# First-layer products of a mixture of experts: split fp32r over 128 rows, or plain fp32 on two row tiles

## The chip, the cores and the metric

One Trainium2 chip, all 8 NeuronCores, the same program on each. The batch of 64 images is split over the cores, 8 images a core; no data passes between cores. The time is that of the slowest core, in microseconds (us) on the device. The engines of a core are TensorE (PE; its weight loads are shown as PEld), VectorE (DVE), ScalarE (ACT), GpSimd (POOL) and the queue of SyncE (SP), which issues every DMA.

## The reference

A two-layer vision tower on 224 x 224 images: 196 tokens of 64 channels an image. In short, with `ln` a layer norm without weights:

```python
h = patches(x) @ W.T + b                                   # 768 -> 64
h = h + multi_query_attention(ln(h))                       # 8 heads of 64, softmax over 196 tokens
g = ln(h); s = g @ Wg.T + bg                               # gate: 8 experts, the best 2, softmax of their scores
h = h + sum_e combine[e] * (relu(g @ W1[e].T + b1[e]) @ W2[e].T + b2[e])      # 64 -> 256 -> 64
y = ln(h); fx = y + linear_attention(ln1(y)); h = h + fx + gelu(ln2(fx) @ m1 + mb1) @ m2 + mb2
z = ln(h); w = z @ wr + br                                 # router: the 97 tokens of largest w
h = h + z + where(selected, (gelu(z @ f1 + fb1) @ f2 + fb2) * w, 0)
```

Everything is fp32. The choice of the two experts and of the 97 tokens compares scores, so the products ahead of a comparison must be close to fp32.

## The kernel before

A core holds its 8 images as 4 pairs, j = 0 to 3. Tokens lie as 98 partitions x 4 groups (`CH`, `G`); the transposed form is 64 channels x 392 tokens (`PAIR`), and one PSUM bank holds 392 fp32 columns. Each engine runs one list of steps written out by hand, `for step, *at in (...)`, in which a step is a small function called with its pair; an engine runs its list in order, and semaphores (`S[...]`) tie the lists together. SyncE has such a list for its DMAs. All orders were laid out ahead; nothing is decided at run time.

The stages, by time in the profile: loading and the first pair's tokens (0 to 40 us), attention of the 4 pairs (to 128), experts of the 4 pairs with layer 1 of the first pairs between them (to 200), and the last part of layer 1 (to the end).

**Split products.** A product that needs more than fp32r carries is made of parts. ScalarE copies the transposed input out of PSUM, rounded to fp32r, into partitions 0 to 63 of `x_in[j]` (`hi_part`, L984). VectorE then writes what the rounding lost into partitions 64 to 127 (`lo_part`, L1282, shown under L1172): 'the residual' below. Weights are held twice over the 128 partitions, as `hi` and `lo`, and `mm2` makes two fp32r matmuls of 128 rows into one bank:

```python
mm(o, hi, x, start=True, stop=False)
return mm(o, lo, x, start=False, stop=True)
```

VectorE makes the two parts of each weight once (`split`): those of the experts' first layer in two halves during the attention of pair 1 (`split_w1`, L1187 and L1190). This form is used for the gate (`gate_mm`), the experts' first layer (`ff1`), the key and query product (`l1_k`), the two MLPs of layer 1 (`l2_in`, `l3_in`) and the router (`l3_w`).

**Experts.** `ff1(j, u)` makes hidden chunks q = 2u and 2u + 1 of 16. Chunk q goes to one of three banks in turn, and TensorE waits until `relu_done` says that chunk q - 3 has been read by ScalarE's `relu` (L1051). `ff2(j, ep)` makes the second layer of two experts as four fp32 matmuls of 64 columns of weights, two at a time side by side. `weigh` (VectorE, L1359) multiplies by the gate weights, which reach it spread over partitions by a DMA through DRAM (`write_comb`, `spread_comb`); `out_proj`, the last product of the attention, reads `ctx_r`, also through DRAM.

**Other fp32 products.** Plain fp32 matmuls are two records each in the trace. `g_mm` of the attention has two fp32 products of 64 rows, 128 columns of weights and 392 columns, one on partitions 0 to 63, one on 64 to 127.

**Layer 1.** `ln_apply` (L1276) writes a normalised pair in four instructions; `turn_l1`, `turn_l2`, `turn_l3` transpose it on TensorE; the part that follows is chosen by `chain[j]`, one bank a pair (pairs 2 and 3 have two more for their MLPs, `MLP_BANKS`). `rank_tokens(j)` (L1447) counts on VectorE, in four instructions, how many router weights exceed each token's. The power -0.5 of each norm is GpSimd's (`rstd_pow`, L434). `idle` and its likes are matmuls whose result is not used.

Of the kernel before, what the change touches and what calls it, by code (L numbers as in the profile page):

```python
# [25 lines left out]
C = 64  # L26
# [23 lines left out]
LN = {"a": 1, "m": 1, "3": 1, "4": 1, "5": 1, "6": 1}  # L50
# [58 lines left out]
def vit_tower(nc, a, out):  # L109

    NP = a["x"].shape[0]
    with ExitStack() as ctx:
# [43 lines left out]
        f1_hi, f1_lo = sb("f1_hi", [128, 256], F32R), sb("f1_lo", [128, 256], F32R)  # L156
        m1_bias = sb("m1_bias", [128, 2])
# [70 lines left out]
        x_in = per_pair("x_in", [128, PAIR], F32R)  # L228


        w1_done = K["w1"].rearrange("p q n -> p (q n)")
        y_n = [w1_done[0:CH, G * C * j:G * C * (j + 1)].rearrange("p (g c) -> p g c", g=G) for j in range(NP)]
# [65 lines left out]
        W_SPLITS = 14  # L298
# [51 lines left out]
        def _(sp):  # L350
# [57 lines left out]
            for step, *at in (  # L408
                    (write_v, 0), (next_x, 2), (read_v, 0, 0), (write_ctx, 0, 0), (write_v, 1), (read_v, 1, 0),
                    (read_v, 0, 1), (write_ctx, 0, 1), (next_x, 3), (write_ctx, 0, 3), (read_v, 1, 1),  # L410
                    (write_ctx, 0, 2), (read_ctx, 0, 1), (write_ctx, 1, 0), (write_v, 2), (write_ctx, 1, 1),
                    (read_v, 2, 0), (read_ctx, 1, 0), (read_v, 2, 1), (write_ctx, 1, 2), (read_ctx, 0, 0),
                    (write_ctx, 1, 3), (write_v, 3), (write_ctx, 2, 0), (read_ctx, 1, 1), (read_v, 3, 0),
                    (write_ctx, 2, 1), (write_ctx, 2, 2), (write_ctx, 2, 3), (read_v, 3, 1), (write_ctx, 3, 0),
                    (read_ctx, 2, 0), (read_ctx, 2, 1), (write_ctx, 3, 2), (write_ctx, 3, 1), (read_ctx, 3, 0),
                    (write_ctx, 3, 3), (write_comb, 0), (read_ctx, 3, 1), (spread_comb, 0), (write_comb, 1),
                    (spread_comb, 1), (write_comb, 2), (spread_comb, 2), (write_comb, 3), (spread_comb, 3),
                    (store_out, 0), (store_out, 1), (store_out, 2), (store_out, 3),
            ):
                step(*at)  # L420
# [3 lines left out]
        def _(pool):  # L424
# [16 lines left out]
            def norm_apply(j, n):  # L441
# [8 lines left out]
                tt(y_n[j][:, :, :], centred[:, :, :], scale, ALU.mult).then_inc(S["ln_m"], 1)  # L450
# [45 lines left out]
            for step, *at in (  # L496
# [16 lines left out]
        def _(pe):  # L513
# [76 lines left out]
            def h0_turn(j):  # L590
# [5 lines left out]
                last.then_inc(S["h0_ready"], 1)  # L596

# [137 lines left out]
            def gate_mm(j):  # L735
# [17 lines left out]
            def ff1(j, u):  # L753

                for q in (2 * u, 2 * u + 1):
                    if j == 0 and q == 0:
                        pe.wait_ge(S["w_split"], W_SPLITS)
# [3 lines left out]
                    if q == 0:  # L761
                        pe.wait_ge(S["xm_split"], j + 1)
# [5 lines left out]
                    mm2(ff1_bank(j, q)[:, 0:PAIR], w1_hi[:, q, :], w1_lo[:, q, :], x_in[j][:, :]).then_inc(S["ff1_ready"], 1)  # L768
# [918 lines left out]
```

## Time and profile before

| what | value |
|---|---|
| runs | 248.22 and 248.99 us, median 248.6 |
| profiled execution | 248.32 us; its slowest core spans 246.5 us |
| spans of the 8 cores | 239.3 to 246.5 us |
| busy on the slowest core | PE 229.5 us (93%), DVE 184.2 (75%), ACT 149.1 (60%), POOL 61.9 (25%) |
| chain that ended last | PE 68% of the span, DVE 18%, DMA 5% |

A busy PE has a matmul in flight, which does not tell that the next could not have begun earlier; so the starts of successive matmuls are what a step costs. In a timeline row the first number is the start, the second the length until the last of the row's instructions ends, and what stands in brackets is the idle time ahead of it with what ended it. "x4" are four instructions in one row. Shapes are partitions x elements; for a matmul, rows x columns of weights, then what streams.

### The profile page before, as it was taken

How to read it: one execution, taken by the hardware profiler on the slowest of the kernel's cores; microseconds unless marked ns; L12 is line 12 of the kernel's file. 1: busy time of each engine (PE TensorE's matmuls, PEld its weight loads, DVE VectorE, ACT ScalarE, POOL GpSimd, SP SyncE). 2: the span in 40 equal slices, each digit the busy share in tenths (PEclk: the TensorE clock that was granted, in tenths of full speed). 3: DMA queues.
4: the chain of work that ended last, by engine and by line, in shares of the span. 5: the costliest groups of instructions: out<-in, count | busy, mean ns of one | idle time of the engine just before them, and what ended most of it. 6: DMA issues, size and time to landing. Idle time of an engine off the chain costs nothing.

```text
span 246.5 us, 5708 instructions; the slowest of 8 cores (239.3 to 246.5 us)
## 1 busy us (share of the span) xinstructions
PE 229.5 (93%) x2032; PEld 162.8 (66%) x2032; DVE 184.2 (75%) x628; ACT 149.1 (60%) x459; POOL 61.9 (25%) x92
## 2 busy tenths in 40 slices
PE   7989989999999999999989899999999997999972
PEld 4676665666666666656657556686676686878751
DVE  1052189889999977999894428679988989859884
ACT  2002299587969677987518366784785761785650
POOL 6010010001000100000341063633356445306353
PEclk9985599999999999999999999999999998879998
DMA  6998500225241344124144441140140000000011
GB/s 148 303 320 267 161 0 5 59 55 184 73 117 45 92 129 109 35 69 136 51 147 109 94 101 34 24 109 5 33 99 3 1 0 3 0 0 0 4 33 34
DMA packets 12540, 19.67 MB, mean 80 GB/s; under 512 B 2456, under 2 KB 9792, under 8 KB 11872
## 3 DMA queue, kind: packets, MB, share of 16 engines
q1 hardware_dynamic: 12512, 19.31, 28.0%
q8 instruction: 16, 0.26, 0.5%
q14 instruction: 12, 0.10, 0.1%
HBM read 15.25 MB, written 4.06 MB: 78 GB/s over the span
## 4 chain that ended last, share of the span: by engine, by line
PE 68%; DVE 18%; DMA 5%; issue 3%; POOL 2%; ACT 2%; SPq 1%; POOLq 0%; DVEq 0%; ACTq 0%
PE bank L519 54%; DMA pack_late<-in_late_dram 5%; PE bank L652 4%; PE bank L679 3%; DVE prob_t L1447 3%; PE bank L602 3%; PE bank L654 2%; DVE x_in L1172 2%; DVE pack_experts L1276 2%; POOL rstd L434 1%; DVE nmax L1292 1%; DVE st L1252 1%; DVE ql L1172 1%; DVE ctx_sb L1172 1%; ACT prob L998 1%
## 5 line engine op out<-in xcount | busy, mean ns | idle before, releaser
L998 ACT ACTIVATE prob<-bank,nmax 98x196 f32<-98x196 f32 x128 | 52.9, 431 | 15.5 <-DVE nmax L1292 13.3
L1051 ACT ACTIVATE hid<-bank,pack_late 128x392 f32<-128x392 f32 x64 | 34.2, 580 | 16.2 <-PE bank L519 16.1
L1292 DVE TENSOR_REDUCE nmax<-bank 98x2 f32<-98x392 f32 x64 | 33.9, 554 | 6.4 <-PE bank L519 5.9
L519 PE MATMUL bank<-x_a,g_sb 64*98 64x196 f32 x256 | 29.8, 351 | 0.4 <-ACT prob L998 0.3
L998 ACT ACTIVATION_READ_ACCUMULATOR prob<-bank,nmax 98x1 f32 x128 | 27.4, 214 | 0.0
L519 PE MATMUL bank<-x_in,w_hi 128*128 128x392 f32 x64 | 24.5, 382 | 0.7 <-DVE ctx_sb L1172 0.7
L519 PE MATMUL bank<-prob_t,v_tok 98*64 98x392 f32 x128 | 24.6, 504 | 0.5 <-issue 0.5
L519 PE MATMUL bank<-hid,pack_experts 128*64 128x392 f32 x128 | 23.9, 503 | 0.0
L519 PEld LDWEIGHTS bank<-x_a,g_sb 64*98 64x98 f32 x256 | 20.2, 168 | 5.4 <-issue 5.0
L1302 DVE COPY prob_t<-bank 98x512 f32<-98x512 f32 x32 | 21.7, 678 | 2.2 <-PE bank L652 2.0
L434 POOL TENSOR_TENSOR rstd_a<-ve_a,pack_attn 98x4 f32<-98x4 f32 x4 | 4.0, 1012 | 73.1 <-DVE ve_a L1258 73.1
L652 PEld LDWEIGHTS bank<-pack_tok,prob 64*98 64x98 f32 x256 | 17.2, 124 | 7.8 <-ACT prob L998 3.9
L519 PE MATMUL bank<-x_in,w_lo 128*128 128x392 f32 x64 | 21.7, 340 | 0.0
L652 PE MATMUL bank<-pack_tok,prob 64*98 64x64 f32 x256 | 20.2, 218 | 0.4 <-ACT prob L998 0.4
L654 PE MATMUL bank<-pack_tok,prob 34*98 34x34 f32 x256 | 17.9, 212 | 0.0
L434 POOL TENSOR_TENSOR rstd<-ve,pack_attn 98x4 f32<-98x4 f32 x12 | 12.3, 1027 | 19.3 <-DVE ve L1258 19.0
L519 PEld LDWEIGHTS bank<-x_in,w_hi 128*128 128x128 f32 x64 | 12.1, 188 | 6.6 <-ACT hid L1051 3.4
L463 POOL TENSOR_TENSOR prob<-prob 128x392 f32<-128x392 f32 x11 | 11.2, 1023 | 19.7 <-DVE prob L1359 19.6
L434 POOL TENSOR_TENSOR rstd_m<-ve_m,pack_attn 98x4 f32<-98x4 f32 x4 | 4.2, 1038 | 47.8 <-DVE ve_m L1258 47.8
L654 PEld LDWEIGHTS bank<-pack_tok,prob 34*98 34x98 f32 x256 | 15.9, 125 | 0.0
L1008 ACT ACTIVATE prob_t<-bank 98x272 f32<-98x272 f32 x32 | 12.9, 405 | 4.1 <-PE bank L654 3.8
L519 PEld LDWEIGHTS bank<-prob_t,v_tok 98*64 98x64 f32 x128 | 8.0, 136 | 10.0 <-issue 9.3
(190 smaller groups left out, 490.7 us busy)
## 6 DMA issues: line engine op xcount, KB each, us to landing
x_px<-in_x_dram SPq DMA_DIRECT2D x3, 1176.0 KB, 8.1
ctx_scratch<-ctx_sb SPq DMA_DIRECT2D x16, 196.0 KB
ctx_r<-ctx_scratch SPq DMA_DIRECT2D x8, 392.0 KB, 3.7
x_px<-comb_scratch SPq DMA_DIRECT2D x4, 392.0 KB, 6.1
g_sb<-comb_scratch SPq DMA_DIRECT2D x4, 392.0 KB, 5.1
pack_experts<-in_experts_dram SPq DMA_DIRECT2D x1, 1536.0 KB, 18.9
pack_late<-in_late_dram SPq DMA_DIRECT2D x1, 1277.5 KB, 12.2
x_px<-in_x_dram SPq DMA_DIRECT2D x1, 784.0 KB, 6.5
```

The source lines that it names most:

```text
L434: nc.gpsimd.tensor_tensor(rstd[n][j][:, :], ve[n][j][:, :], half[:, :], ALU.pow).then_inc(S[f"pow_{n}"], 1)
L463: nc.gpsimd.tensor_tensor(prod[j % 2][:, 0, :], prod[j % 2][:, 0, :], prod[j % 2][:, ep, :], ALU.add).then_inc(S["prod_sum"], 1)
L519: return nc.tensor.matmul(o, l, r, start=start, stop=stop)
L602: last = nc.tensor.transpose(o[0:wide, g_cols(g)], y[:, g, 0:wide], ident[0:CH, 0:CH])
L652: upper = nc.tensor.transpose(bank[1][0:CH, k * UP:(k + 1) * UP], p[0:UP, 4 * hh + q, cols], ident[0:UP, 0:UP])
L654: lower = nc.tensor.transpose(bank[6][0:CH, k * DOWN:(k + 1) * DOWN], p[UP:CH, 4 * hh + q, cols], ident[UP:CH, UP:CH])
L998: last = nc.scalar.activation(prob[c][0:CH, n * TOK:(n + 1) * TOK], bank[b][0:CH, i * TOK:(i + 1) * TOK], ACT.Exp, bias=nmax[c][:, n:n + 1 ...
L1008: nc.scalar.activation(turned(u % 2, hh)[:, :, :, UP:CH], fresh(bank[6], DOWN), ACT.Copy).then_inc(S["pt_act"], 1)
L1051: nc.scalar.activation(hid[:, ep % 2, q % 4, :], ff1_bank(j, q)[:, 0:PAIR], ACT.Relu, bias=b1_c[:, q:q + 1]).then_inc(S["relu_done"], 1)
L1172: return V.tensor_tensor(o, x, y, op)
L1292: V.tensor_reduce(nmax[c][:, n:n + 3:2], bank[slot_banks("q", j, s // 2)[k % 2]][0:CH, 0:PAIR].rearrange("p (n t) -> p n t", n=2), AX_X, A ...
L1302: V.tensor_copy(turned(u % 2, hh)[:, :, :, 0:UP], fresh(bank[1], UP)).then_inc(S["pt_dve"], 1)
```

## The change

It puts plain fp32 in the place of the split form in four uses: the gate, the experts' first layer, and both MLPs and the router of pairs 2 and 3. The normalised pair is written twice side by side (`y_n` is now 98 x 4 x 2 x 64), so that its transposition fills 128 partitions with two like copies; ScalarE copies them whole into `x_in[j]` (`whole`), and no residual is made. `ff1` then uses partitions 0 to 63 for the even chunk and 64 to 127 for the odd one, one fp32 matmul each (two records), into two banks. The key and query product, and the MLPs of pairs 0 and 1, keep the split form (`x_r`). The split of the experts' weights is gone; a copy of 392 columns (`fill_spare`) gives the `idle` matmuls their operand. GpSimd writes the second copy of the expert norm. Every engine's list of steps is in a new order.

```diff
-LN = {"a": 1, "m": 1, "3": 1, "4": 1, "5": 1, "6": 1}
+LN = {"a": 1, "m": 2, "3": 1, "4": 1, "5": 1, "6": 1}
...
+        spare = sb("spare", [128, PAIR], F32R)
...
-        x_in = per_pair("x_in", [128, PAIR], F32R)
+        x_in = per_pair("x_in", [128, PAIR])
+        x_r = per_pair("x_r", [128, PAIR], F32R)
+        upper, lower = slice(0, C), slice(C, 2 * C)
...
-                tt(y_n[j][:, :, :], centred[:, :, :], scale, ALU.mult).then_inc(S["ln_m"], 1)
+                for k in range(2):
+                    tt(y_n[j][:, :, k, :], centred[:, :, :], scale, ALU.mult).then_inc(S["ln_m"], 1)
...
-                pe.wait_ge(S["xm_split"], j + 1)
+                pe.wait_ge(S["xm_hi"], j + 1)
                 for g in range(G):
-                    o = bank[4][0:CH, PAIR + g * EXPERTS:PAIR + (g + 1) * EXPERTS]
-                    mm(o, x_in[j][:, g_cols(g)], wg_hi[:, :], start=True, stop=False)
-                    last = mm(o, x_in[j][:, g_cols(g)], wg_lo[:, :], start=False, stop=True)
+                    last = mm(bank[4][0:CH, PAIR + g * EXPERTS:PAIR + (g + 1) * EXPERTS], x_in[j][lower, g_cols(g)],
+                              K["wg"][lower, :])
...
-                for q in (2 * u, 2 * u + 1):
+                for q, r in ((2 * u, upper), (2 * u + 1, lower)):
...
                     at_least(pe, S["relu_done"], HCH * j + q - 2)
-                    mm2(ff1_bank(j, q)[:, 0:PAIR], w1_hi[:, q, :], w1_lo[:, q, :], x_in[j][:, :]).then_inc(S["ff1_ready"], 1)
+                    mm(ff1_bank(j, q)[:, 0:PAIR], K["w1"][r, q, :], x_in[j][r, :]).then_inc(S["ff1_ready"], 1)
...
+            def mlp_rows(j, k, ready, w, r, copied):
+
+                pe.wait_ge(S[copied], j + 1)
+                pe.wait_ge(S["moe_added"], NP)
+                mm(mlp_bank(j, k)[:, 0:PAIR], w[r, k * 128:(k + 1) * 128], x_in[j][r, :]).then_inc(S[ready], 1)
...
             def l3_w(j):
-                pe.wait_ge(S["l3_split"], j + 1)
-                mm2(chain[j][0:CH, 0:PAIR], wr_hi[:, :], wr_lo[:, :], x_in[j][:, :]).then_inc(S["l3_w"], 1)
+                if MLP_BANKS[j]:
+                    pe.wait_ge(S["l3_hi"], j + 1)
+                    mm(chain[j][0:CH, 0:PAIR], wr_f[upper, :], x_in[j][upper, :]).then_inc(S["l3_w"], 1)
+                else:
+                    pe.wait_ge(S["l3_split"], j + 1)
+                    mm2(chain[j][0:CH, 0:PAIR], wr_hi[:, :], wr_lo[:, :], x_r[j][:, :]).then_inc(S["l3_w"], 1)
...
+            def whole(j, src, ready, copied):
+
+                act.wait_ge(S[ready], j + 1)
+                nc.scalar.activation(x_in[j][:, :], src[:, 0:PAIR], ACT.Copy).then_inc(S[copied], 1)
...
             def hi_xm(j):
-                hi_part(j, bank[4], "xm_t", "xm_hi")
+                whole(j, bank[4], "xm_t", "xm_hi")
...
-            def split_w1(b):
+            def fill_spare():
 
                 dve.wait_ge(S["w_experts"], 16)
-                w = slice(8 * b, 8 * b + 8)
-                split(w1_hi[:, w, :], w1_lo[:, w, :], K["w1"][:, w, :], 1.0)
+                V.tensor_copy(spare[:, :], K["w1"].rearrange("p q n -> p (q n)")[:, 0:PAIR]).then_inc(S["w_split"], 1)
...
-                    ln_apply(n, j, lambda g: fx[j][:, g, :], lambda g: y_n[j][:, g, :], "l2_xt", j)
+                    ln_apply(n, j, lambda g: fx[j][:, g, :], lambda g: y_n[j][:, g, :, :] if MLP_BANKS[j] else y_n[j][:, g, 0, :], "l2_xt", j)
...
-            def lo_xm(j):
-
-                lo_part(j, bank[4], "xm_hi", "xm_split")
...
-                    (add_fx, 3), (store_w_i, 1), (norm_stats, 3, "5"), (rank_tokens, 0), (add_h4, 2),
...
+                    (store_k_t, 3), (lo_l3, 1), (q_norm, 3), (store_kx, 3), (rank_tokens, 0), (k_norm, 3),
```

TensorE, experts of pair 1, chunks 4 to 9 of 16. Before (`w1_hi`, `w1_lo` are two matmuls of a chunk; `prob1` is `moe_out` of pair 0):

```order
L519 MATMUL bank0<-x_in1,w1_hi 128x392
L519 MATMUL bank0<-x_in1,w1_lo 128x392
L519 MATMUL bank1<-x_in1,w1_hi 128x392
L519 MATMUL bank1<-x_in1,w1_lo 128x392
L519 MATMUL bank2<-pack_late,prob1 98x64 x4
L519 MATMUL bank7<-x_in1,w1_hi 128x392
L519 MATMUL bank7<-x_in1,w1_lo 128x392
L519 MATMUL bank0<-x_in1,w1_hi 128x392
```

In the changed kernel (line numbers are its own):

```order
L607 MATMUL bank4<-pack_tok,y_n2 128x98 x4
L520 MATMUL bank0<-x_in1,pack_experts 128x392
L520 MATMUL bank1<-x_in1,pack_experts 128x392
L520 MATMUL bank2<-pack_late,prob1 98x64 x4
L520 MATMUL bank7<-x_in1,pack_experts 128x392
L520 MATMUL bank0<-x_in1,pack_experts 128x392
L520 MATMUL bank2<-hid,pack_experts 64x392 x4
L520 MATMUL bank1<-x_in1,pack_experts 128x392
L520 MATMUL bank7<-x_in1,pack_experts 128x392
```

A chunk is one matmul in the place of two, two chunks stand together as before, and some other step stands between one two and the next.

VectorE, last stretch, around pair 3's sum `fx3` of the linear attention. Before (`x_in1` and `x_in2` are residuals of pairs 1 and 2 on their way to a router and an MLP, `m_t3` and `m_bd3` steps of pair 3's chain, `rank_w0` the ranking of pair 0):

```order
L1172 TENSOR_TENSOR x_in1<-bank6,x_in1 64x392
L1407 RECIPROCAL krec3<-ksum3 32x1 x2
L1172 TENSOR_TENSOR x_in2<-bank0,x_in2 64x392
L1431 COPY q_t3<-bank4 64x196
L1473 COPY m_t3<-bank4 64x4x2x4 x2
L1439 TENSOR_SCALAR m_bd3<-bank4,krec3 32x64 x2
L1172 TENSOR_TENSOR fx3<-bank4,x3b3 98x256
L1431 COPY w_i1<-bank6 98x4
L1252 BN_STATS st_53<-fx3 98x6 x4
L1255 BN_AGGR mv_53<-st_53 98x2 x4
L1258 TENSOR_SCALAR ve_53<-mv_53 98x4
L1447 SCALAR_TENSOR_TENSOR prob_t1,rank_w0<-prob_t0,w_i0,pack_late 98x196 x4
```

In the changed kernel (`ctx_sb1<-bank0` is `add_h4` of pair 2; the normalisation of `fx3` is the next row):

```order
L1470 SCALAR_TENSOR_TENSOR prob_t1,rank_w0<-prob_t0,w_i0,pack_late 98x196 x4
L1430 RECIPROCAL krec3<-ksum3 32x1 x2
L1454 COPY q_t3<-bank4 64x196
L1496 COPY m_t3<-bank4 64x4x2x4 x2
L1477 SCALAR_TENSOR_TENSOR w_sel0<-rank_w0,w_i0 98x4
L1462 TENSOR_SCALAR m_bd3<-bank4,krec3 32x64 x2
L1193 TENSOR_TENSOR fx3<-bank4,x3b3 98x256
L1454 COPY w_i1<-bank6 98x4
L1276 BN_STATS st_53<-fx3 98x6 x4
L1279 BN_AGGR mv_53<-st_53 98x2 x4
L1282 TENSOR_SCALAR ve_53<-mv_53 98x4
L1193 TENSOR_TENSOR ctx_sb1<-bank0,base2 98x256
```

The ranking of pair 0 has moved from behind pair 3's sum to the place of the first of the two residuals; that residual now stands five rows further up, behind the copy `k_t3`, and the other is gone.

VectorE, further on, between the normalisation of pair 3's MLP output (`pack_experts<-ctx_sb1`, `y_n3<-ctx_sb1`) and the ranking of pair 2. Before, with pair 3's residual (`x_in3`) ahead of the ranking:

```order
L1276 TENSOR_SCALAR pack_experts<-ctx_sb1,mv_63,rstd_63 98x64 x4
L1172 TENSOR_TENSOR x31<-bank6,pack_late 98x256
L1172 TENSOR_TENSOR x_in3<-bank4,x_in3 64x392
L1447 SCALAR_TENSOR_TENSOR prob_t1,rank_w2<-prob_t0,w_i2,pack_late 98x196 x4
L1172 TENSOR_TENSOR x32<-bank0,pack_late 98x256
```

In the changed kernel:

```order
L1300 TENSOR_SCALAR y_n3<-ctx_sb1,mv_63,rstd_63 98x128 x4
L1454 COPY w_i2<-bank0 98x4
L1193 TENSOR_TENSOR x31<-bank6,pack_late 98x256
L1470 SCALAR_TENSOR_TENSOR prob_t1,rank_w2<-prob_t0,w_i2,pack_late 98x196 x4
L1193 TENSOR_TENSOR x32<-bank0,pack_late 98x256
```

The residual is gone from between the two.

## Rows read from the trace of the kernel before

**Rows 1.** Spans of cores, with the mean granted clock of TensorE

```profile
core 6: 246.5 us, clock 0.956
```

**Rows 2.** Windows: stretch, length, busy us (instructions) by engine, clock, DMA share, GB/s

```profile
160.00:180.00 20.00, 20.00 (x135) 14.10 (x136) 16.62 (x66) 13.60 (x35) 7.28 (x8) 1.00 0.27 65
...
220.00:247.00 27.00, 18.66 (x156) 16.47 (x154) 18.94 (x88) 12.11 (x19) 12.15 (x16) 0.94 0.06 16
```

**Rows 3.** Waits, 40 to 128 us: who for whom, us in total, times, longest

```profile
PE bank L519 <- issue: 0.5, 1, 0.5
```

**Rows 4.** Groups by form: busy us, mean ns | idle before, releaser

```profile
L1190 DVE SCALAR_TENSOR_TENSOR w_lo<-pack_experts,w_hi 128x1024 fp32r<-128x1024 f32 x2 | 2.5, 1226 | 0.1
...
L1276 DVE TENSOR_SCALAR y_a<-bank,mv_a,rstd_a 98x128 f32<-98x128 f32 x16 | 5.4, 399 | 0.0
...
L1276 DVE TENSOR_SCALAR pack_experts<-fx,mv,rstd 98x64 f32<-98x64 f32 x16 | 4.0, 309 | 0.4 <-POOL rstd L434 0.4
...
L434 POOL TENSOR_TENSOR rstd<-ve,pack_attn 98x4 f32<-98x4 f32 x12 | 12.3, 1027 | 19.3 <-DVE ve L1258 19.0
...
L450 POOL TENSOR_TENSOR pack_experts<-centred,rstd_m 98x256 f32<-98x256 f32 x4 | 2.5, 628 | 0.3
```

**Rows 5.** Timeline, TensorE, attention: start us, length us, count

```profile
65.90 0.92 PE L519 MATMUL bank<-x_a,a_w 64*128 64x392 f32 x4
66.75 0.55 PE L519 MATMUL bank<-x_a,pack_attn 64*64 64x196 f32 x4
...
68.94 0.86 PE L519 MATMUL bank<-x_a,a_w 64*128 64x392 f32 x4
69.73 1.54 PE L519 MATMUL bank<-prob_t,v_tok 98*64 98x392 f32 x8
```

**Rows 6.** Timeline, TensorE, experts

```profile
150.26 0.43 PE L519 MATMUL bank<-x_in,w_hi 128*128 128x392 f32 x1
...
151.15 2.85 PE L519 MATMUL bank<-hid,pack_experts 128*64 128x392 f32 x16
...
153.93 0.45 PE L519 MATMUL bank<-x_in,w_hi 128*128 128x392 f32 x1
...
154.75 0.50 PE L750 MATMUL bank<-pack_tok,comb 98*128 98x98 f32 x4
```

**Rows 7.** Timeline, experts: a product, its relu on ScalarE, the weight load it frees

```profile
157.68 0.34 PE L519 MATMUL bank<-x_in,w_lo 128*128 128x392 f32 x1
...
158.05 1.55 ACT L1051 ACTIVATE hid<-bank,pack_late 128x392 f32<-128x392 f32 x3 [0.95 <-PE bank L519]
...
158.69 0.19 PEld L519 LDWEIGHTS bank<-x_in,w_hi 128*128 128x128 f32 x1 [0.30 <-ACT hid L1051]
```

**Rows 8.** Timeline, DMA queue and TensorE, first experts

```profile
131.32 0.38 SPq L376 DMA_DIRECT2D ctx_r<-ctx_scratch  x1
...
137.96 1.55 PE L519 MATMUL bank<-ctx_r,pack_attn 128*64 128x196 f32 x16 [1.17 <-issue]
```

**Rows 9.** Timeline, VectorE, last stretch

```profile
216.86 0.56 DVE L1172 TENSOR_TENSOR x_in<-bank,x_in 64x392 fp32r<-64x392 f32 x1
...
221.32 0.42 DVE L1172 TENSOR_TENSOR fx<-bank,x3b 98x256 f32<-98x256 f32 x1 [1.58 <-PE bank L519]
...
223.31 0.41 DVE L1447 SCALAR_TENSOR_TENSOR prob_t<-prob_t,w_i,pack_late 98x196 f32<-98x196 f32 x1
...
224.69 0.41 DVE L1172 TENSOR_TENSOR ctx_sb<-bank,base 98x256 f32<-98x256 f32 x1
225.03 1.04 DVE L1276 TENSOR_SCALAR pack_experts<-fx,mv,rstd 98x64 f32<-98x64 f32 x4
...
231.65 0.42 DVE L1172 TENSOR_TENSOR ctx_sb<-bank,base 98x256 f32<-98x256 f32 x1
...
236.59 0.56 DVE L1172 TENSOR_TENSOR x_in<-bank,x_in 64x392 fp32r<-64x392 f32 x1 [0.81 <-ACT x_in L984]
...
240.08 0.87 DVE L1447 SCALAR_TENSOR_TENSOR prob_t<-prob_t,w_i,pack_late 98x196 f32<-98x196 f32 x1
```

More of the change, by code:

```diff
@@ L884, in turn_xm @@
                 at_least(pe, S["comb_stored"], j)
-                turn_norm(y_n[j], bank[4], "ln_m", j, "xm_t")
+                turn_norm(flat(y_n[j]), bank[4], "ln_m", j, "xm_t", 2 * C)
             def turn_l1(j):
@@ L908, in l2_in @@
             def l2_in(j, k):
-                mlp_in(j, k, "l2_split", "l2_ff", "l2_gelu", m1_hi, m1_lo)
+                if MLP_BANKS[j]:
+                    mlp_rows(j, k, "l2_ff", K["m1"], lower if k else upper, "l2_hi")
+                else:
+                    mlp_in(j, k, "l2_split", "l2_ff", "l2_gelu", m1_hi, m1_lo)
             def l2_out(j):
@@ L914, in l3_in @@
             def l3_in(j, k):
-                mlp_in(j, k, "l3_split" if MLP_BANKS[j] else "l3_wis", "l3_ff", "l3_gelu", f1_hi, f1_lo)
+                if MLP_BANKS[j]:
+                    mlp_rows(j, k, "l3_ff", K["f1"], upper if k else lower, "l3_hi")
+                else:
+                    mlp_in(j, k, "l3_wis", "l3_ff", "l3_gelu", f1_hi, f1_lo)
             def l3_out(j):
@@ new lines, in _ @@
+                    (turn_probs, 3, 3, 0), (weigh_v, 3, 2), (out_proj, 1, 0), (out_proj, 1, 1), (out_proj, 1, 2),
+                    (out_proj, 1, 3), (turn_ctx, 3, 2), (turn_probs, 3, 3, 1), (h1_turn, 1), (turn_xm, 0),
+                    (weigh_v, 3, 3), (out_proj, 2, 0), (gate_mm, 0), (turn_ctx, 3, 3), (out_proj, 2, 1),
+                    (out_proj, 2, 2), (ff1, 0, 0), (out_proj, 2, 3), (ff1, 0, 1), (turn_gate, 0), (ff1, 0, 2),
+                    (turn_xm, 1), (h1_turn, 2), (ff1, 0, 3), (ff2, 0, 0), (ff1, 0, 4), (gate_mm, 1), (ff2, 0, 1),
@@ L1110, in hi_l2 @@
             def hi_l2(j):
-                hi_part(j, chain[j], "l2_xt", "l2_hi")
+                (whole if MLP_BANKS[j] else hi_part)(j, chain[j], "l2_xt", "l2_hi")
             def hi_l3(j):
-                hi_part(j, chain[j], "l3_xt", "l3_hi")
+                (whole if MLP_BANKS[j] else hi_part)(j, chain[j], "l3_xt", "l3_hi")
             for step, *at in (
                     (store_tok, 0), (store_xt, 0), (store_g, 0, 0), (store_g, 0, 1), (store_g, 0, 2), (store_g, 0, 3),
-                    (exps, 0, 0, 0), (exps, 0, 0, 1), (store_tok, 1), (exps, 0, 0, 2), (exps, 0, 0, 3),
+                    (exps, 0, 0, 0), (store_tok, 1), (exps, 0, 0, 1), (exps, 0, 0, 2), (exps, 0, 0, 3),
@@ new lines, in _ @@
+                    (relu, 2, 13), (relu, 2, 14), (k_bias_add, 1), (relu, 2, 15), (store_comb, 3), (k_exp, 1),
+                    (relu, 3, 0), (relu, 3, 1), (relu, 3, 2), (relu, 3, 3), (q_exp, 1), (relu, 3, 4), (relu, 3, 5),
+                    (hi_l2, 0), (l2_gelu, 0, 0), (relu, 3, 6), (relu, 3, 7), (relu, 3, 8), (l2_gelu, 0, 1),
+                    (relu, 3, 9), (relu, 3, 10), (relu, 3, 11), (hi_l1, 2), (relu, 3, 12), (relu, 3, 13),
+                    (k_bias_add, 2), (relu, 3, 14), (relu, 3, 15), (k_exp, 2), (hi_l2, 1), (hi_l3, 0), (q_exp, 2),
@@ new lines, in _ @@
+                    (store_m, 0), (add_fx, 0), (k_max, 1), (weigh, 2, 1), (norm_stats, 0, "5"), (q_shift, 1),
+                    (weigh, 2, 2), (k_norm, 1), (norm_apply, 0, "5"), (store_k_t, 1), (weigh, 2, 3), (q_norm, 1),
+                    (store_kx, 1), (lo_l2, 0), (add_experts, 2), (norm_stats, 2, "3"), (store_qm, 1),
+                    (norm_apply, 2, "3"), (store_m, 1), (norm_apply, 2, "4"), (add_fx, 1), (weigh, 3, 0),
+                    (weigh, 3, 1), (norm_stats, 1, "5"), (lo_l1, 2), (add_h4, 0), (norm_stats, 0, "6"),
@@ new lines, in _ @@
+                    (norm_apply, 1, "5"), (k_max, 2), (norm_apply, 0, "6"), (weigh, 3, 2), (weigh, 3, 3), (k_norm, 2),
+                    (q_shift, 2), (store_k_t, 2), (lo_l2, 1), (lo_l3, 0), (q_norm, 2), (add_experts, 3), (store_kx, 2),
+                    (norm_stats, 3, "3"), (store_qm, 2), (norm_apply, 3, "3"), (store_m, 2), (add_h4, 1),
+                    (norm_apply, 3, "4"), (norm_stats, 1, "6"), (add_fx, 2), (lo_l1, 3), (norm_stats, 2, "5"),
+                    (norm_apply, 1, "6"), (k_max, 3), (norm_apply, 2, "5"), (store_w_i, 0), (q_shift, 3),
```

359 lines of the change are left out of this document (168 added, 191 removed).

## Prediction

> **What bounds the kernel now.** I read the cores first: the slowest spans 246.5 us at a mean granted clock of 0.956 [rows 1]; the profiled execution took 248.32 us, so 1.82 us lie around that span, and it stands 0.3 us under the median of the runs, 248.6. The sum is made against 248.3.
>
> The windows come next. In the experts' stretch TensorE is busy 20.00 of 20 us, VectorE 16.62, ScalarE 13.60 and GpSimd 7.28 [rows 2]. The waits of the attention say the same: what TensorE waited for by its own sequencer is 0.5 us, once [rows 3]. Up to 200 us a change is therefore worth what it takes from the distance between the starts of TensorE's steps. The last stretch is of another kind: TensorE is busy 18.66 of 27 us, VectorE 18.94, ScalarE 12.11 and GpSimd 12.15 [rows 2]. None is full; there one pair's chain runs from engine to engine (a sum and a norm on VectorE, a power of 1.03 us on GpSimd [rows 4], a transposition on TensorE, a copy on ScalarE, a residual on VectorE, the products), and what counts is what stands in that chain.
>
> **The change, part by part.**
>
> *The split of the experts' weights* leaves VectorE in the attention: two instructions of 1.23 us for the low parts alone [rows 4]. TensorE is full there, so VectorE's gain is cover and not path. What can move the end is the order of steps and DMAs. The bounds are a gain of the one wait of 0.5 us [rows 3] and a loss of one wait of the size of the DMA wait below, 1.17 [rows 8], taken as 1.0. I take a gain of 0.3, nearer the row of this stretch.
>
> *The entry to the experts.* The normalisation and the copy of pair 3 come earlier and the residual goes, some 0.9 us as I read it: the residual's 0.56 and a distance of one step. But TensorE soon stops at pair 3's `out_proj` for 1.17 us [rows 8], and `ctx_r`, which it reads, is issued by SyncE at 131.32, 6.6 us before. That issue is tied to other stores ahead of it in the queue, so an earlier arrival only lengthens the wait. I take 0.0; should the reads come earlier too, the gain is at most 0.9, which the range of this whole front takes in. GpSimd's second copy of the norm costs 0.63 us a pair [rows 4]; GpSimd's idle 12.7 of 20 us [rows 2] hides it, and without that cover it would be 0.63 once, for the first pair.
>
> *The experts' first layer.* Each of the 4 pairs of images has 8 steps of two chunks, 32 in all. Before, a step is four matmuls of 128 rows. Where the second layer follows, it takes 151.15 - 150.26 = 0.89 us; where transpositions follow, 154.75 - 153.93 = 0.82 [rows 6]. Counting the order, some 14 steps are of the first sort and 18 of the second. The new form stands already in the attention: two fp32 products of 64 rows, 128 columns of weights and 392 columns, on the two halves of the partitions. They take 66.75 - 65.90 = 0.85 us together, or 69.73 - 68.94 = 0.79 [rows 5]. So the two row tiles do overlap, and the step hardly gets shorter. Bounds: all at 0.79 saves 14 x 0.10 + 18 x 0.03 = 1.9 us; all at 0.85 saves 14 x 0.04 - 18 x 0.03 = 0.0. I take the middle, a gain of 1.0. The row with 0.85 follows products of another tile size; the other follows products of 64 rows. Beside these rows stands the Trainium skill, TensorEngine Tiling (Array Packing), Key Properties: a change of tiling mode, not of the tile alone, drains TensorE. By that all 32 steps, which follow products of 128 rows or go to them, take the 0.85, the term is 0.0 and the time 1.0 us longer than the sum below; the rows differ in that sense, by 0.06.
>
> *Waits on relu.* With the halves side by side the two chunks of a step end together. A relu frees its bank 158.69 - 158.02 = 0.67 us after its product's end (157.68 + 0.34), and ScalarE makes one in 1.55 / 3 = 0.52 [rows 7]. The second chunk of a step uses the bank of the first chunk of the step ahead, so two steps cannot start closer than 0.85 + 0.67 = 1.52 us: a step of 0.79 needs 0.73 of other work behind it. Before, TensorE's weight load paid 0.30 in such a place [rows 7]. The order puts other work behind each step; most of it is 2.85 us or 0.50 [rows 6], and in about three places it is a single short step. 3 x 0.37 = 1.1 lost; bounds 0 and 2. The gate saves 8 records, about as much as a wait behind it costs: 0. The experts together: +0.1.
>
> *The last stretch.* The residual of pair 2's MLP, 0.56 [rows 9], leaves the place ahead of pair 3's `m_t`, and that of pair 1's router moves up, but the ranking of pair 0 comes there: 224.69 - 223.31 = 1.38 [rows 9]. Double width makes a normalisation 4 x (0.399 - 0.309) = 0.36 longer [rows 4]. VectorE's next steps have 1.58 of idle time ahead of `fx` [rows 9], which takes up what is added. Up to `fx` I take 0.0, bounds -1.0 and +1.0. From `fx` at 221.32 to `add_h4` of pair 3 at 231.65, 10.33 us [rows 9]: the ranking no longer stands between the sum and its normalisation, which now waits for GpSimd's power instead: the sum's statistics, about 1.9, and 1.03 against the 3.71 before (225.03 - 221.32), some 0.8 less; the residual of 0.56 is gone; 0.36 is added: a gain of 1.0, bounds 2.0 and 0. From `add_h4` to the ranking of pair 3 at 240.08, 8.43 us: the residual with its wait for the copy, 0.81 + 0.56 [rows 9], becomes the wait for a copy twice as high alone; 0.36 is added. A gain of 0.8, bounds 1.4 and 0. Behind it the ranking of pair 3 and the output are untouched. Together -1.8, bounds -4.4 and +1.0.
>
> The sum is -0.3 + 0.1 - 1.8 = -2.0, so 248.3 - 2.0 = **246.3 us**. With each term moved half way to its better bound it is 243.5 (0.1, 0.45, 0.45, 0.55 and 1.3 less), half way to its worse one 249.6 (0.65, 0.3, 0.5, 0.45 and 1.4 more); that is the forecast's own range.
>
> **The rivals.** *Faster in full.* Every term at its better end: front -0.5 and -0.9, first layer -1.9 with no wait on relu, last stretch -4.4: 7.7 less, and the best of it, say 6.5 as the ends seldom fall together, gives 241.8. For it: the last stretch is a chain, and three instructions leave it. Against: TensorE is full in 160 us of the span.
>
> *No gain.* What the last stretch loses in residuals is taken back by the next in line, the power on GpSimd and the products at a granted clock of 0.94 there [rows 2]: 248.3, perhaps 249.
>
> *Slower, by the relu.* The two chunks' relus come due together, and TensorE waits behind each of the 18 steps that have no second layer for cover. With nothing between two steps that is 0.73 each, 18 x 0.73 = 13.1, less the 2.0 and the 1.1 already counted: 258.3. It passes 2% (a loss of 7.3 on the 246.3) when the work between such steps is under 0.73 - 0.47 = 0.26 us in the mean. Against it: the shortest piece that the rows show is a transposition group of 0.50. In the same place a smaller form of it, 0.2 more on each, adds 3.6: 249.9.
>
> *Not overlapping.* Should the two tiles run one behind the other, a step's four records, taken at the 0.43 that one record of 392 columns lasts [rows 6], take 1.7 us, 0.9 more than two tiles side by side: 32 x 0.9 = 29 more, 277. Against it [rows 5], which show the same shapes, four records within 0.86.
>
> **How the numbers follow.** The forecast has a chance of 0.55, faster in full 0.24, no gain 0.13, slower by the relu or tiles that don't overlap 0.08. The measurement tells about 2% from no change, 5 us: below 243.6 or above 253.6. Faster by over 2%: the rival's 0.24 and 0.06 of the forecast's lower edge, 0.30. Slower: 0.07. Within: 0.63. The range goes from 241.0, which holds most of the faster rival, to 250.0, which holds the case of no gain and the small form of the wait.
>
> **What would show it.** In the changed profile, starts of successive steps behind a first-layer step 0.79 to 0.85 apart; weight loads that wait for ScalarE's `hid`, some 1 us in all; a longer wait at pair 3's `out_proj` with the same issue time of `ctx_r`; less than 18.76 us from `fx` of pair 3 to its ranking (240.08 - 221.32), about 17. I would be wrong if the attention itself got shorter or longer by more than 1 us, if those weight loads waited 5 us or more, or if the last stretch began at another time than the front terms give.

## The result and the profile after

The changed kernel takes 254.6 us (median of 11 runs) against 248.2 of the kernel before on the same chip: a ratio of 1.025, 95% interval 1.021 to 1.030. It is slower, where 246.3 and a range of 241 to 250 had been forecast. The profiled execution took 254.27 us. Times in this document are medians of all runs of a kernel; ratios compare only runs in the faster of the two states that the chip shows, and are the figure to go by.

The first two rows are the cores with the least and the most span; columns as in [rows 1].

```profile
core 2: 242.8 us, clock 0.980
...
core 5: 252.5 us, clock 0.939
```

Both run the same list of instructions, and one ends 9.7 us behind the other. The windows of the last 50 us show where most of it comes from: first core 5, then core 2 in one of these stretches, then the slowest core of the kernel before in the same (columns as in [rows 2]).

```profile
210.00:220.00 10.00, 9.03 (x60) 6.66 (x60) 9.28 (x43) 8.02 (x14) 3.39 (x5) 1.00 0.00 0
220.00:230.00 10.00, 9.69 (x89) 8.43 (x89) 8.35 (x39) 6.46 (x10) 4.90 (x7) 1.00 0.04 12
230.00:240.00 10.00, 8.87 (x36) 5.77 (x35) 5.20 (x24) 3.94 (x6) 2.90 (x5) 0.60 0.00 1
240.00:250.00 10.00, 8.07 (x35) 5.75 (x34) 4.09 (x17) 1.66 (x3) 4.34 (x7) 0.50 0.07 21
```

```profile
230.00:240.00 10.00, 7.85 (x57) 5.63 (x57) 7.62 (x27) 3.87 (x8) 5.55 (x9) 0.99 0.07 21
```

```profile
230.00:240.00 10.00, 8.30 (x65) 7.03 (x64) 8.08 (x36) 5.40 (x9) 5.13 (x7) 1.00 0.07 20
```

From 232 us core 5 runs at a granted clock of 0.50, the lower of TensorE's two levels (1.2 of 2.4 GHz), to its end: 36 TensorE instructions in 10 us, where core 2 does 57. Seven of the eight cores do so, from 228 to 232 us on. The kernel before stands at 1.00 from 230 to 240 on its slowest core.

The stages, as medians over the eight cores of each profiled execution, in us. They come from the starts of three instructions (the first matmul of the first layer, the first one behind the last of the second layer, and `fx` of pair 3) and from the span's end.

| | experts begin | experts | to `fx` 3 | `fx` 3 to the end | half level in the last stretch |
|---|---|---|---|---|---|
| before | 126.6 | 67.6 | 23.2 | 25.3 | 7.7 |
| changed | 123.1 | 72.9 | 22.2 | 31.2 | 20.1 |
| difference | -3.5 | +5.3 | -1.0 | +5.9 | |

So two stages that the forecast left alone or gave a gain lost 5 to 6 us each. They are two separate questions.

**In the experts**, TensorE's timeline of core 5. The rows answer to [rows 6]: a step is now one row of four records. Line numbers are each kernel's own.

```profile
132.35 0.93 PE L520 MATMUL bank<-x_in,pack_experts 64*128 64x392 f32 x4
133.12 0.78 PE L520 MATMUL bank<-pack_late,x_in 64*98 64x8 f32 x8
...
145.26 0.56 PE L607 MATMUL bank<-pack_tok,y_n 98*128 98x98 f32 x4
145.75 1.18 PE L520 MATMUL bank<-x_in,pack_experts 64*128 64x392 f32 x4
146.86 0.91 PE L520 MATMUL bank<-pack_late,prob 128*98 128x64 f32 x8
...
157.49 0.50 PE L753 MATMUL bank<-pack_tok,comb 98*128 98x98 f32 x4
157.92 0.93 PE L520 MATMUL bank<-x_in,pack_experts 64*128 64x392 f32 x4
158.78 1.54 PE L520 MATMUL bank<-hid,pack_experts 128*64 128x392 f32 x8
```

A step starts 0.86 us ahead of what follows it (157.92 to 158.78). Where the gate's 64-row products follow, it is 0.77 (132.35 to 133.12): going back to 128 rows costs 0.09 of the 0.86. Behind the short transposition of 145.26 it takes 1.11, since its second chunk waits. And the four transpositions `comb` hold TensorE for 157.92 - 157.49 = 0.43 us. In the split form the same four, ahead of a step of 128 rows, take 0.29 (core 1 of the kernel with the MLPs alone changed, below):

```profile
140.56 0.50 PE L758 MATMUL bank<-pack_tok,comb 98*128 98x98 f32 x4
140.85 0.43 PE L523 MATMUL bank<-x_r,w_hi 128*128 128x392 f32 x1
```

That 0.14 is outside every first-layer row. Summed over the stage from the starts of the records (medians of the cores): the 32 steps, without other records inside them, 26.45 us before and 28.81 after; the last record ahead of each step but the first, 5.24 and 7.71. That is 2.36 + 2.47 = 4.83 of the 5.3.

**In the last stretch**, TensorE on core 5, a little ahead of the fall:

```profile
227.25 3.04 PE L520 MATMUL bank<-pack_late,ctx_r 128*98 128x64 f32 x32
230.83 0.55 PE L607 MATMUL bank<-pack_tok,y_n 98*128 98x98 f32 x4 [0.54 <-DVE y_n L1300]
231.97 0.97 PE L520 MATMUL bank<-x_in,wr_f 64*98 64x392 f32 x1 [0.59 <-ACT x_in L1005]
```

Two gaps of 0.54 and 0.59 us come one behind the other, and the first records behind them run at the half level (0.97 us long; 0.57 on core 2). Core 2 has the same two gaps and keeps its clock to 239.7 us, and the kernel before has gaps of 0.48 and 0.90 there (core 6, 229.37 and 235.50) without a fall: such gaps don't decide a fall by themselves. The first gap waits for a normalisation on VectorE that takes long in this order (last section):

```profile
227.86 2.92 DVE L1300 TENSOR_SCALAR y_n<-ctx_sb,mv,rstd 98x128 f32<-98x128 f32 x4
```

### The profile page after: what moved, and what is told of

Its sections match the earlier page's. It is cut to its first block, busy times and chain, and to the rows that moved or that the text cites. A ratio compares the mean times of both kernels' runs of the same rounds, so it can differ in the third digit from the quotient of the medians.

```text
span 252.5 us, 5697 instructions; the slowest of 8 cores (242.8 to 252.5 us)
## 1 busy us (share of the span) xinstructions
PE 239.4 (95%) x2030; PEld 151.0 (60%) x2030; DVE 177.9 (70%) x617; ACT 150.0 (59%) x459; POOL 63.8 (25%) x96
## 4 chain that ended last, share of the span: by engine, by line
PE 72%; DVE 13%; issue 6%; DMA 5%; POOL 2%; SPq 1%; POOLq 0%; ACT 0%; DVEq 0%
PE bank L520 58%; DMA pack_late<-in_late_dram 5%; PE bank L684 4%; PE bank L657 3%; PE bank L607 3%; PE bank L659 2%; DVE y_n L1300 2%; DVE nmax L1315 1%; DVE prob_t L1470 1%; DVE st L1276 1%; POOL rstd L434 1%; DVE mv L1279 1%; DVE prob_t L1325 1%; DVE x_r L1193 1%; PE bank L888 1%
## 5 line engine op out<-in xcount | busy, mean ns | idle before, releaser
L520 PE MATMUL bank<-x_in,pack_experts 64*128 64x392 f32 x128 | 32.0, 540 | 0.2 <-DVE ctx_sb L1193 0.2
L520 PE MATMUL bank<-x_a,g_sb 64*98 64x196 f32 x256 | 29.0, 341 | 0.4 <-ACT prob L1019 0.4
L520 PEld LDWEIGHTS bank<-x_a,g_sb 64*98 64x98 f32 x256 | 19.4, 162 | 5.6 <-issue 5.5
L657 PE MATMUL bank<-pack_tok,prob 64*98 64x64 f32 x256 | 20.1, 218 | 0.5 <-ACT prob L1019 0.4
L520 PEld LDWEIGHTS bank<-x_in,pack_experts 64*128 64x128 f32 x128 | 11.3, 184 | 9.5 <-issue 4.4
L520 PEld LDWEIGHTS bank<-hid,pack_experts 128*64 128x64 f32 x128 | 7.9, 136 | 13.2 <-issue 9.5
L520 PEld LDWEIGHTS bank<-pack_late,ctx_r 128*98 128x98 f32 x128 | 14.4, 197 | 1.7 <-DVE w_i L1454 0.6
```

Source lines behind the costliest of these rows:

```text
L520: return nc.tensor.matmul(o, l, r, start=start, stop=stop)
L657: upper = nc.tensor.transpose(bank[1][0:CH, k * UP:(k + 1) * UP], p[0:UP, 4 * hh + q, cols], ident[0:UP, 0:UP])
```

## The experiments

Theories: **A**, the end is long because the clock falls behind such gaps and stays low; **B** and **C**, the experts are long by the form of the products, and of that a part is the price of the border between 128-row and 64-row products. The rivals: the new order, or the steps themselves.

**Filled gaps.** In TensorE's list:

```diff
-(l2_out, 3), (turn_l3, 2), (l3_w, 2),
+(l2_out, 3), (idle, 3, 3), (turn_l3, 2), (idle, 3, 3), (l3_w, 2),
```

> The changed kernel with six more matmuls whose result is not used: three behind pair 3's layer-2 product and three behind the transposition that follows, where TensorE waited 0.54 and 0.59 us. Theory A (the last 20 us are long because TensorE's clock falls to the half level behind these gaps and stays there): the clock holds until some 8 us before the end on most cores, the span from fx of pair 3 to the end goes from 31 to 25 us, the run from 254.6 to 248 to 250. Rival (the fall comes from the new products themselves, not from the gaps): half level from 230 us as before, 254 to 256.

250.1 us, ratio 1.009 (1.004 to 1.013). From `fx` 3 to the end 24.7 us, for 31.2; the half level in the last stretch is down from 20.1 to 2.7. The experts stay at 73.0. Core 0:

```profile
220.00:230.00 10.00, 9.97 (x83) 8.14 (x82) 9.08 (x43) 5.03 (x9) 5.61 (x7) 1.00 0.04 12
230.00:240.00 10.00, 8.46 (x61) 5.78 (x57) 7.62 (x27) 4.48 (x8) 5.64 (x8) 0.99 0.07 21
```

```profile
227.65 0.78 PE L520 MATMUL bank<-spare 128*128 128x392 f32 x3
228.39 0.56 PE L607 MATMUL bank<-pack_tok,y_n 98*128 98x98 f32 x4
228.72 0.78 PE L520 MATMUL bank<-spare 128*128 128x392 f32 x3
229.53 0.57 PE L520 MATMUL bank<-x_in,wr_f 64*98 64x392 f32 x1
```

The same products, the same order, six matmuls more: 6.5 us of the stage back. Theory A holds: with work in these gaps the clock stays up, and nothing of what the MLPs compute is to blame.

**The fillers of the kernel before, taken away.**

```diff
-(idle, 2, 3), (l3_w, 2), (l3_in, 2, 0), (idle, 1, 3), (l3_in, 2, 1), (l3_wi, 2), (idle_end, 6), (turn_l3, 3),
+(l3_w, 2), (l3_in, 2, 0), (l3_in, 2, 1), (l3_wi, 2), (turn_l3, 3),
```

> The kernel before without nine of its matmuls of unused result, those ahead of and behind the router product of pair 2 in the last 15 us. Theory A (the clock of the end hangs on what fills TensorE's gaps there): half level some 10 us earlier on most cores, 2 to 4 us longer, 251 to 253. Rival: the fillers only take room, the time is the same or 0.5 shorter.

The clock fell on all eight cores (core 0 below), as Theory A has it, but to 0.66 in that window only, as it came back: half level 12.7 us in the last stretch for 7.7, `fx` 3 to the end 26.7 for 25.3. The run is 248.7 us, 1.001 (0.997 to 1.006). So the clock did as Theory A says, and the run's time is the rival's: the 2 to 4 us did not come.

```profile
230.00:240.00 10.00, 8.04 (x47) 7.45 (x47) 6.44 (x27) 3.16 (x6) 4.18 (x7) 0.66 0.10 31
```

**Order against products.** Three kernels. First, the changed instructions in the order of before:

> The changed kernel's instructions in the order that the five engines and SyncE had before (the residuals and splits that no longer exist left out). Theory B (the experts are longer by the products' form): first layer's first product to second layer's last stays near 72 us, and a step near 0.9. Rival (the new order costs it): 67 to 68 as before. For the end, Theory A with the order at fault: no fall of the clock at 230, 250 to 252 in all; with the products at fault: 254 to 256.

255.6 us (ratio 1.027, 1.015 to 1.038). Experts 74.5, `fx` 3 to the end 25.2. Theory B: with the order of before the experts are no shorter, 1.6 longer, so the new form lengthens them without the new order: by 6.9 us over the 67.6. Of these, the records ahead of the steps give 2.3 (7.55 for 5.24, with the neighbours of before) and the steps 4.0 (30.43 for 26.45), twelve of which are stretched, by 3.2 over 0.86. And the end is as before, though the run misses the 250 to 252 expected for that case: the long half level came with the new order and its place for the fillers, not with the products.

Second, the products of before in the new order:

> The kernel before (split products, residuals, split of the experts' weights) in the changed kernel's order, the ten steps that exist only there put in where their operands are ready. Theory B: experts 67 to 69 us long, last stretch at the full clock as before, 246 to 249. Rival (the order is at fault): experts 70 us or more, half level from 230 us, 252 to 256.

264.2 us (ratio 1.047, 1.034 to 1.061), worse than both, with experts of 72.8, and the end falls to the half level too (30.3 us). By the figures set for it this is the rival's result: order at fault. But the residuals that I put into that order make TensorE wait (four transpositions of a pair take 0.75 us there, 0.37 before): it sits idle for 2.8 us of the experts, for 0.9 in the kernel before and 0.2 in the changed one. That is 1.9 of the 5.2 us over before; the other 3.3 are not idle time. So this run doesn't clear the order.

Third, only the first layer and the gate split, in the new order:

> The changed kernel with the gate and the experts' first layer split again (weights split, residual, two fp32r products of 128 rows), MLPs of pairs 2 and 3 in plain fp32 as changed, the changed order. Theory B: experts 67 to 69 us, the last stretch as in the changed kernel with its half level from 230 us: 250 to 252. If the last stretch's clock hangs on what comes ahead in the experts, it holds: 245 to 247. Rival (order): experts 70 us or more, 254.

256.7 us (ratio 1.028, 1.015 to 1.041), experts 72.9, with the same 2.8 us of idle time: again the rival's figure. The two kernels leave open what the new order costs split products, some 3 us by this reading; what the first one shows, that the form alone is enough, stands. The last stretch here, instruction for instruction that of the changed kernel, kept the clock on six of eight cores (24.8 us in the median). So this order lets the clock fall and doesn't decide it for every core.

**The price of the border, by itself.** In the kernel with the MLPs alone changed (next), where every first-layer step has 128 rows:

```diff
+                    if j < 3 and q % 2 == 0:
+                        mm(ff1_bank(j, q)[:, 480:488], w1_hi[0:64, 0, :], w1_hi[0:64, 0, 0:8])
```

> The kernel with the MLPs alone changed (first layer split, 128 rows), and in pairs 0 to 2 one small matmul of unused result, 64 rows and 8 columns, ahead of each of 24 first-layer steps. Theory C (a border between 128-row and 64-row products costs about 0.15 us each way it is crossed, paid by the record ahead): each step and the record ahead take 0.2 to 0.35 us more together, the experts 68.0 to 73 to 76 us. Rival D (no price at a border): only the small matmul's own time, as in the kernel with 128 rows in it, 1 to 2 us in all.

> The same with the small matmul on 128 rows: no change of row tiling, the same extra instruction and weight load. Both theories: 0.03 to 0.1 us each, the experts 69 to 70.5 us. If this takes as long as the 64-row one, the border has no price of its own.

Experts 74.1 us with the 64-row one, 69.9 with the 128-row one, 68.0 without. At the same place, 64 rows first, then 128:

```profile
139.81 0.50 PE L758 MATMUL bank<-pack_tok,comb 98*128 98x98 f32 x4
140.24 0.27 PE L523 MATMUL bank<-w_hi 64*128 64x8 f32 x1
140.44 0.45 PE L523 MATMUL bank<-x_r,w_hi 128*128 128x392 f32 x1
```

```profile
140.62 0.50 PE L758 MATMUL bank<-pack_tok,comb 98*128 98x98 f32 x4
140.91 0.25 PE L523 MATMUL bank<-w_hi 128*128 128x8 f32 x1
141.02 0.43 PE L523 MATMUL bank<-x_r,w_hi 128*128 128x392 f32 x1
```

The transpositions go from 0.29 to 0.43, the value of the changed kernel, and the small matmul from 0.11 to 0.20: in and out, (74.1 - 69.9) / 24 = 0.17 us a step in the mean, as nothing is added on the way in behind second-layer products. Theory C holds. By the Trainium skill (TensorEngine Tiling (Array Packing), Key Properties) a change of tiling mode drains TensorE; these rows agree, with a price of 0.14 on the way in and 0.09 on the way out. The 0.09 is also what a step of the changed kernel takes more where 128 rows follow (0.86 for 0.77, above).

**Do the two row tiles overlap?** `(2 * u + 1, lower)` becomes `(2 * u + 1, upper)` in `ff1`:

> The kernel with the filled gaps, and both chunks of a first-layer step on partitions 0 to 63. If the two row tiles run side by side in the changed kernel, a step of 0.86 becomes 1.5 to 1.7 us, 32 x 0.7 = 22 us more, some of it returned where chunks waited for a relu: about 268 to 272. If they ran one behind the other anyway: no change, 250.

```profile
143.18 1.58 PE L520 MATMUL bank<-x_in,pack_experts 64*128 64x392 f32 x4
144.69 1.54 PE L520 MATMUL bank<-hid,pack_experts 128*64 128x392 f32 x8
```

A step takes 1.51 us (144.69 - 143.18) for 0.86, the experts 91.8 for 73.0. The spans of the profiled execution are 262 to 266 us; the two timed runs, 268 and 304, differ too much for a ratio. The tiles do overlap.

**The waits on relu.** Four banks in turn for pairs 0 and 1, in the kernel with the filled gaps:

```diff
-        FF1_BANKS = ((1, 7, 6), (1, 7, 0), (1, 7, 0), (1, 7, 4))
+        FF1_BANKS = ((1, 7, 6, 5), (1, 7, 6, 0), (7, 0, 1), (7, 4, 1))
-                    at_least(pe, S["relu_done"], HCH * j + q - 2)
+                    at_least(pe, S["relu_done"], HCH * j + q - (3 if j < 2 else 2))
```

> The kernel with the filled gaps, and four banks in turn, not three, for the first-layer chunks of pairs 0 and 1, so that a chunk waits for the relu of four chunks before. Theory C: the three stretched steps of these pairs (about 0.25, 0.25 and 0.5 over 0.86 us) become 0.86, the experts 1.0 us shorter, the run 249. Rival D: no step changes.

```profile
148.47 0.56 PE L607 MATMUL bank<-pack_tok,y_n 98*128 98x98 f32 x4
148.95 0.93 PE L520 MATMUL bank<-x_in,pack_experts 64*128 64x392 f32 x4
149.81 0.91 PE L520 MATMUL bank<-pack_late,prob 128*98 128x64 f32 x8
```

The step that took 1.11 us takes 0.86; the 32 steps sum to 28.39 for 28.81. Experts 72.4, 0.6 less for the 1.0 expected, and the run, 251.4 (1.011, 1.005 to 1.018), shows no gain over 250.1. The wait is real and small.

**Second layer in halves**, to put its products ahead of most first-layer steps:

```diff
-            def ff2(j, ep):
+            def ff2(j, ep, hc):
...
-                    (ff2, 1, 1), (ff1, 1, 6), (ff2, 1, 2), (ff1, 1, 7), (turn_l1, 0), (turn_gate, 2), (ff1, 2, 0),
+                    (ff2, 1, 1, 1), (ff1, 1, 6), (ff2, 1, 2, 0), (ff1, 1, 7), (turn_l1, 0), (turn_gate, 2), (ff2, 1, 2, 1),
```

> The kernel with the filled gaps, and TensorE's order in the experts changed: the second layer's four matmuls are two steps of two, and where it can be one of them is the last thing ahead of a first-layer step, so that some step of 0.7 us lies behind nearly every first-layer step and the record ahead of it is the second layer's. Theory C (of the 5.3 us that the experts lost, about 2.5 are paid in the last record ahead of a first-layer step, 0.18 for 0.03 us, where the row tiling begins, and about 1.5 by second chunks that wait for a relu): the experts go from 72.9 to 70 us, the run from 250.1 to 247 to 248. Rival D (the steps themselves are longer, and the price is paid at any border): experts at 72 to 73, the run at 250.

264.7 us (ratio 1.047, 1.037 to 1.057), experts 85.4: a miss. The border ahead of a step is dear behind a second-layer product too: the last such record takes 0.42 us ahead of a step, of either form, where records of the second layer take 0.18 in the mean. 23 steps now have it ahead of them, for 9, which is 14 x 0.24 = 3.4 us. The rest came with a list that the other engines' lists were not laid out for: TensorE sits idle for 6.4 us of the experts, for 0.2 with the filled gaps, and VectorE's `m_bd` waits 3.0 us once on core 6.

**The MLPs and the router of pairs 2 and 3 alone**, all else as before:

> The order of before, with the MLPs and the router of pairs 2 and 3 alone in plain fp32; gate and first layer split as before. Theory: the experts are 67.6 us as before; the last stretch from the second layer's end to fx of pair 3 is 1 us shorter and from there to the end the same or 0.5 shorter: 247 to 248. If the new products of the MLPs lower the clock by themselves, the last stretch is 4 us longer: 252.

246.9 us, ratio 0.996 (0.991 to 1.000). Experts 68.0, to `fx` 3 22.4 (before 23.2), to the end 25.2 (25.3). The first of the two gains came, the second didn't. It is the best kernel of the study; its interval just reaches 1.000, so the gain of 1 us is not shown.

On it, the ranking of pair 0 moved to [rows 9]'s 1.58 us of idle time, and five fillers around 203 us:

```diff
-(store_m, 3), (add_fx, 3), (store_w_i, 1), (norm_stats, 3, "5"), (rank_tokens, 0),
+(store_m, 3), (rank_tokens, 0), (add_fx, 3), (store_w_i, 1), (norm_stats, 3, "5"),
```

> The kernel with the MLPs alone changed, the ranking of pair 0 moved ahead of the sum of pair 3, where VectorE waits 1.58 us for TensorE, and five more matmuls of unused result in two gaps of 0.93 and 0.60 us around 203 us, where half of the cores fell to the half level for 3 to 7 us. Theory: 0.8 us less from the ranking's place, 0.5 to 1.5 on cores that fell: 245 to 246, 1 to 1.5% under the kernel before. Rival: the waits move to GpSimd's power and the next copy, 246.9 as without these.

248.4 us, 1.004 (1.000 to 1.008). The falls around 205 us went (half level 1.4 us for 3.1), but `fx` 3 to the end is 25.1 and the stretch ahead of it 23.0 for 22.4. The 1.58 us stood on three cores of the kernel before; in the kernel with the MLPs alone changed the wait is 0.77 on all eight, so a ranking of 1.38 delays `fx`. Behind it the normalisation waits 0.21 for GpSimd's power, as the rival has it. No gain in the run.

And the changed kernel's order up to the experts, with the splits kept:

> The kernel with the MLPs alone changed, with the changed kernel's order up to the first step of the experts (TensorE, ScalarE, VectorE and SyncE), the order of before from there on. Theory E (the experts begin some 1.5 us earlier by the order of the front, whatever the products): first step of the first layer at 121 to 125 us on most cores, 1.5 us earlier than with the old order at the same time at half level, and the run at 245 to 246. Rival (the earlier start belongs to the products, the missing split of the weights and the copies): it begins as with the old order, 246.9.

247.2 us, 1.002 (0.999 to 1.006). The experts begin at 125.1 for 126.5, with 1.7 us less at the half level ahead of them, worth 0.85; half a us is the order's. They then take 68.7 for 68.0. What the front gains, the entry gives back; no gain in the run.

## Why the prediction was wrong, step by step

- **What bounds the kernel**: right for the experts. TensorE is full there, and 4.8 of the 5.3 us that they lost stand in its steps and the records ahead of them.
- **The first layer, -1.0: the step that failed.** The length of a step, 0.79 to 0.85, was nearly right: 0.86. But the step before was shorter than the 0.89 and 0.82 of [rows 6] taken 14 and 18 times: 26.45 / 32 = 0.83, and the second layer follows 7 of the 32 steps, not 14. Without what stretches five of them (1.5 us, next point) the steps give +0.9 in place of -1.0. Worse, the term looked at the distance from a step's start to what follows, and the border's price on the way in lies ahead of that start, in the last record of the neighbour: +2.5 that had no term. The sentence on the drain took 0.06 from two rows of [rows 5] that both follow 64-row products, so neither has this border ahead of it. The trace of before held such a place: the last of four `ctx_t` transpositions (128 rows) takes 0.20 us ahead of a 64-row product, and the others 0.11 (medians, 40 to 200 us).
- **Waits on relu, +1.1**: right in kind, near in size. Five steps are stretched, by 1.5 us over 0.86; before, one at most is (0.95 us on the slowest core). Four banks for half of the work took 0.4 of it; how much of the rest is the relu's, no run isolates. The sign set for it, 5 us of weight loads that wait for `hid`, could not tell: such loads wait 5.1 us in the kernel before and 7.6 in the changed one (cores 6 and 5, 120 to 200 us).
- **The two tiles overlap**: right, by the run with one tile.
- **The last stretch, -1.8 at the clock of before.** At that clock (filled gaps) it is 1.0 to `fx` 3, where 0.0 was taken, and 0.6 behind it: near the sum, by luck, as its terms missed both ways. The 1.58 us ahead of `fx`, taken as cover, are 0.77 on five of the eight cores. `fx` to `add_h4` gave 0.8 of the forecast 1.0 (9.5 for 10.3 us). From there to pair 3's ranking 0.5 was lost where 0.8 was to be gained (8.9 for 8.4). The residual is gone, but the waits grew: 1.07 us for GpSimd ahead of the normalisation (0.75 before) and 0.87 for the router's product ahead of the ranking of pair 2. Core 0 with the filled gaps:

```profile
231.06 1.11 DVE L1302 TENSOR_SCALAR y_n<-ctx_sb,mv,rstd 98x128 f32<-98x128 f32 x4 [1.07 <-POOL rstd L434]
233.04 0.16 DVE L1456 COPY w_i<-bank 98x4 f32<-98x4 f32 x1 [0.87 <-PE bank L888]
```

- **The clock of the end, not in the sum: +6.5, the second step that failed.** With the 0.6 gained it makes the +5.9 of the stage. The clock stood only as a reason for the case of no gain. TensorE's lists of the two kernels told which fillers were gone and which had moved; a sum that rests on a latency chain needed the question which gap has lost its filler, and what the granted clock does behind it.
- **The front, -0.3.** The experts begin 3.5 us earlier; over 1 us was a sign of being wrong. The wait at pair 3's `out_proj`, which was to grow, is 0.31 us for 1.17 (slowest cores). 3.4 us less at the half level in the front is worth 1.7 of it. The products have no part in it: in the order of before they begin the experts at 126.0 with 1.7 us less at the half level, which is that level's 0.85 and no more. About 0.5 came with the order alone, in the last run above. The rest, 1.3, stays open: later output projections, as they now stand behind the first steps, are part of it by the order, but no run isolates them.
- **The rivals.** *Slower by the relu* named the right engine, place and sign, and the wrong mechanism; 258 was its price and 254.6 the time, made of two others. *Faster in full* failed by its premise that the terms of the experts end at 0.79. *No gain* named the waits on GpSimd's power and the clock, and priced the clock at nothing like 6.5.

## What to carry to other kernels

When a product changes its row tiling, count the borders, and read each price from the start of the last record ahead to the start of the first record behind: 0.17 us in and out in the test of 24 steps here. Tiles that overlap didn't win that back here, where the form before took 0.83 us a step. And when work leaves a stretch in which matmuls of unused result hold TensorE's clock, look for the gaps that open: here two of half a us cost 6 on seven of eight cores.

## What the runs showed of the hardware

- Four records of 64 rows on two tiles take 0.86 us with borders, 1.51 on one tile.
- The half level can last: in the last stretch at most 4.7 us at a time before, 18 to 20.5 in the changed kernel, with TensorE busy 8.87 and 8.07 of 10 us meanwhile.
- A normalisation of double width, pair 2's, took 2.93 us for four instructions on VectorE while GpSimd ran elementwise operations one behind the other; pair 3's took 1.11 at 231.06, above, with GpSimd idle. Core 0 with the filled gaps, VectorE and then GpSimd:

```profile
225.40 2.93 DVE L1302 TENSOR_SCALAR y_n<-ctx_sb,mv,rstd 98x128 f32<-98x128 f32 x4
```

```profile
225.28 0.78 POOL L457 TENSOR_TENSOR x3b<-x,base 98x256 f32<-98x256 f32 x1
226.03 0.73 POOL L470 TENSOR_TENSOR base<-h,fx 98x256 f32<-98x256 f32 x1
226.83 0.73 POOL L472 TENSOR_TENSOR base<-base,pack_late 98x256 f32<-98x256 f32 x1
227.51 0.74 POOL L479 TENSOR_TENSOR base<-y_n,ctx_sb 98x256 f32<-98x256 f32 x1
```

Each of the four took as long as one of GpSimd's. The Trainium skill (SBUF — State Buffer, SBUF: two separate sides) tells of a port pair that VectorE and GpSimd lock in turn for a whole instruction; these rows look like it. In the order of before pair 2's normalisation, with GpSimd idle, takes 1.12 us (below), and there the clock holds; no run changed GpSimd's work alone, so neither the lock nor its part in the fall is shown.

```profile
229.19 1.12 DVE L1304 TENSOR_SCALAR y_n<-ctx_sb,mv,rstd 98x128 f32<-98x128 f32 x4 [1.07 <-POOL rstd L434]
```
